# A decoder layer with a selective scan: the adds of the scan's products three steps behind, a ring of four for them, and one scratch place for squares

### Which function is being tuned?

```python
x = layernorm(x + attention_1(x))            # 16 heads of 32, one key head, causal
x = layernorm(x + scan(ctx, z=x))
x = layernorm(x + block_2(x))                # block_2 has its own residuals

def scan(c, z):                              # c: 4 x 512 x 256
    u = silu(causal_conv4(c @ in_proj.T) + conv_b)          # 512 channels
    dt_low, Bm, Cm = split(x_proj @ u)                      # 16, 16, 16
    dt = softplus(dt_proj @ dt_low + dt_proj_b)
    for t:                                                  # 16 states n per channel
        state[d, n] = state[d, n] * exp(dt[d] * A[d, n]) + dt[d] * u[d] * Bm[n]
        y[d] = sum_n state[d, n] * Cm[n]
    return (y + D * u) * silu(z)

def block_2(h):                              # 16 query heads, 4 key heads of 128
    q, k, v = rmsnorm(h) @ (q_w, k_w, v_w)
    q, k = rope(rmsnorm(q)), rope(rmsnorm(k))               # squares summed over 128
    h = h + causal_attention(q, k, v) @ o_w
    return h + top2_of_8_experts(rmsnorm(h))
```

### Which lines change?

The ring of products (hc) has four places instead of three, and TensorE adds step i - 3 in slot i instead of i - 2. With it the finish of a chunk moves from slot 2 of the next chunk to slot 3, the two adds made up for move from slot 3 to slot 4, and at the end of a row three adds are left over instead of two. GpSimd waits for the add of step i - 4 instead of i - 3. The scratch tile that takes the squares (sqj, of which only the sums along it are used) has one place instead of two, so that ScalarE's squares of a tile wait until those of the tile before, not of the one before that, are written.

```diff
--- before.py
+++ after.py
@@ -52,7 +52,7 @@
 
 
 SLOTS, CHUNKS = 3, 12
-RING, AHEAD = 3, 4
+RING, AHEAD, HRING, LAG = 3, 4, 4, 3
 STEPS = NS * NC
 SKIP = 2
 SHARED = 2 * (H2 - SKIP) + KV * NT
@@ -178,7 +178,7 @@
         den, rden = rb("den", [P, 2, NT]), rb("rden", [P, 2, NT])
         mx1, nmx1b = rb("mx1", [P, 2, 2]), rb("nmx1b", [P, 2, 2])
         den1, rden1b = rb("den1", [P, NT, 4, 4]), rb("rden1b", [P, NT, 4, 4])
-        sqj = rb("sqj", [P, 2, 512])
+        sqj = rb("sqj", [P, 512])
         ssq, rms = rb("ssq", [P, NT, 4]), rb("rms", [P, NT, 4])
         stat, mv, rstd = rb("stat", [P, NT, 6]), rb("mv", [P, NT, 2]), rb("rstd", [P, NT])
         rs2 = rb("rs2", [P, NT, 2])
@@ -193,7 +193,7 @@
         bcr = rb("bcr", [P, RING, 2, T])
         dA = rb("dA", [P, AHEAD, T])
         dBu = rb("dBu", [P, 2, T])
-        st, hc = rb("st", [P, RING, T]), rb("hc", [P, RING, T])
+        st, hc = rb("st", [P, RING, T]), rb("hc", [P, HRING, T])
 
 
         k2T = kv2[:, 0, :].rearrange("p (h t) -> p h t", h=KV)
@@ -489,22 +489,22 @@
                         else:
                             wait1(dtp_out, NC)
                     wait1(hc_ok, i + 1)
-                    ya_ps.by(mm(ps[:, 7, :], ident[:], hc[:, i % RING, :], start=(n == 0), stop=(n == NS - 1)))
+                    ya_ps.by(mm(ps[:, 7, :], ident[:], hc[:, i % HRING, :], start=(n == 0), stop=(n == NS - 1)))
 
                 def slot(i):
                     if i is None:
                         return
                     c, n = divmod(i, NS)
-                    if c == 0 or n < 2 or n > 3:
-                        if i >= 2:
-                            add(i - 2)
-                    elif n == 3:
+                    if c == 0 or n < LAG or n > LAG + 1:
+                        if i >= LAG:
+                            add(i - LAG)
+                    elif n == LAG + 1:
                         for k in range(2):
                             add(NS * c + k)
 
                 def end():
-                    add(STEPS - 2)
-                    add(STEPS - 1)
+                    for i in range(STEPS - LAG, STEPS):
+                        add(i)
 
                 return come_in, x_dbl, delta, slot, end
 
@@ -926,10 +926,10 @@
                 hidden_out(1)
                 for t in range(NT):
                     wait(k2_ps, t + 1)
-                    if t >= 2:
-                        wait(ksq, t - 1)
+                    if t:
+                        wait(ksq, t)
                     for g in range(KV):
-                        ins = go(sqj[:, t % 2, g * D2:(g + 1) * D2], ps[:, KBANKS[t], g * D2:(g + 1) * D2], ACT.Square,
+                        ins = go(sqj[:, g * D2:(g + 1) * D2], ps[:, KBANKS[t], g * D2:(g + 1) * D2], ACT.Square,
                                  accum_out=ssq[:, t, g:g + 1])
                     ksq.by(ins)
                     if t + 2 < NT:
@@ -953,9 +953,9 @@
                         n = NT * c + t
                         wait(q2_ps, n + 1)
                         wait(*((qrms, NT * (c - 1) + t + 1) if c else (krms, t + 1)))
-                        wait(*((qsq, n - 1) if n >= 2 else (ksq, NT)))
+                        wait(*((qsq, n) if n else (ksq, NT)))
                         for g in range(G2):
-                            ins = go(sqj[:, n % 2, g * D2:(g + 1) * D2], ps[:, t, g * D2:(g + 1) * D2], ACT.Square,
+                            ins = go(sqj[:, g * D2:(g + 1) * D2], ps[:, t, g * D2:(g + 1) * D2], ACT.Square,
                                      accum_out=ssq[:, t, g:g + 1])
                         qsq.by(ins)
 
@@ -1153,7 +1153,7 @@
                             fold(c + 1, n - 3)
                         if n == 3 + NF:
                             inputs(c + 1)
-                    if n == 2 and c:
+                    if n == LAG and c:
                         finish(c - 1)
 
                 return taps, absolute, fold, inputs, finish, slot
@@ -1432,9 +1432,9 @@
                     c, n = divmod(i, NS)
                     pool.wait_ge(bc_in[i % RING], r * (16 * per_row(RING, i)) + 16 * uses(RING, i))
                     wait1(scan_ok, i + 1)
-                    if i >= RING:
-                        wait1(ya_ps, i - RING + 1)
-                    hc_ok.by(tt(hc[:, i % RING, :], st[:, i % RING, :], bcr[:, i % RING, 1, :], ALU.mult))
+                    if i >= HRING:
+                        wait1(ya_ps, i - HRING + 1)
+                    hc_ok.by(tt(hc[:, i % HRING, :], st[:, i % RING, :], bcr[:, i % RING, 1, :], ALU.mult))
 
                 return slot
 
```

### Where does the old version spend its time?

How to read it: one execution, slowest core, us unless ns; L and a number is a source line. 1 busy time by engine, 2 the same in 40 slices (tenths; PEclk the granted TensorE clock), 3 DMA queues, 4 the chain that set the end, 5 groups by cost and what they waited for, 6 DMA issues and landing times. The chain is left out here.

```text
span 2556.7 us, 31382 instructions
## 1 busy us (share of the span) xinstructions
PE 2200.0 (86%) x8143; PEld 1149.3 (45%) x8143; DVE 1440.0 (56%) x2383; ACT 1070.7 (42%) x3031; POOL 630.1 (25%) x620
## 2 busy tenths in 40 slices
PE   4776788989998889899988898999789996699994
PEld 1332244544543445445434454454345554455552
DVE  3699865766477557664775666647743332311113
ACT  1554236444465354443643644436434443122221
POOL 0244321323212213232122222221220000133332
PEclk9788799999989999999899999999989998799997
DMA  4344312333422113334222133433211001743335
GB/s 140 141 156 151 130 51 74 124 107 118 163 92 75 65 62 132 99 133 147 92 80 71 58 124 107 140 133 100 75 50 33 34 1 46 252 114 66 67 66 156
DMA packets 99887, 257.33 MB, mean 101 GB/s; under 512 B 13312, under 2 KB 14848, under 8 KB 99024
## 3 DMA queue, kind: packets, MB, share of 16 engines
q1 hardware_dynamic: 90960, 234.69, 27.5%
q0 software_dynamic: 8736, 20.45, 4.3%
HBM read 230.85 MB, written 24.79 MB: 100 GB/s over the span
## 5 line engine op out<-in xcount | busy, mean ns | idle before, releaser
L1437 POOL TENSOR_TENSOR hc<-st,bcr 128x512 f32<-128x512 f32 x256 | 360.6, 1408 | 1069.3 <-DVE st L1147 913.1
L1147 DVE TENSOR_TENSOR_SCAN st<-dA,dBu 128x512 f32<-128x512 f32 x256 | 342.9, 1340 | 31.1 <-ACT dA L836 1.5
L492 PE MATMUL ps<-hc,ident 128*128 128x512 f32 x512 | 295.6, 670 | 60.8 <-POOL hc L1437 38.3
L454 PE MATMUL ps<-wring,xT 128*128 128x512 f32 x768 | 343.9, 598 | 1.7 <-ACT xT L920 1.7
L454 PE MATMUL ps<-wring,attnT 128*128 128x512 f32 x640 | 281.7, 596 | 11.6 <-DVE attnT L1173 6.3
L454 PEld LDWEIGHTS ps<-wring,xT 128*128 128x128 f32 x768 | 144.4, 191 | 181.9 <-issue 179.7
L674 PE MATMUL ps<-kv,qT 128*128 128x512 f32 (+3 forms) x512 | 183.6, 478 | 39.5 <-ACT prob L969 36.6
L836 ACT ACTIVATE dA<-dtv,a_neg 128x512 f32<-128x512 f32 x256 | 184.8, 726 | 63.8 <-DVE st L1147 63.8
L449 PE MATMUL ps<-ident,prob 128*128 128x128 f32 x1280 | 199.1, 284 | 12.9 <-ACT prob L969 7.1
L1142 DVE TENSOR_TENSOR dBu<-du,bcr 128x512 f32<-128x512 f32 x256 | 204.1, 797 | 6.2 <-DVE qrot L1272 0.7
L1644 PE MATMUL ps<-wgu,xT 128*128 x624 | 202.1, 468 | 4.5 <-issue 2.4
(11 more groups left out here) (201 smaller groups left out, 3030.6 us busy)
## 6 DMA issues: line engine op xcount, KB each, us to landing
bcr<-bc_scratch SPq DMA_DIRECT2D x256, 512.0 KB, 3.7
wring<-in_qw SPq DMA_DIRECT2D x16, 1024.0 KB, 5.0
wring<-in_ow SPq DMA_DIRECT2D x16, 1024.0 KB, 6.8
wgu<-in_wgu SPq DMA_DIRECT2D x8, 1408.0 KB, 7.1
wring<-in_kvw SPq DMA_DIRECT2D x8, 1024.0 KB, 8.7
xT<-in_xT SPq DMA_DIRECT2D x4, 1024.0 KB, 6.8
wring<-in_wo SPq DMA_DIRECT2D x4, 1024.0 KB, 7.1
wring<-wq_scratch SPq DMA_DIRECT2D x4, 1024.0 KB, 8.7
```

What stands on the lines that cost most here:

```text
L454: last = mm(dst, lhs(k), rhs(k), start=(k == 0), stop=(k == n - 1))
L492: ya_ps.by(mm(ps[:, 7, :], ident[:], hc[:, i % RING, :], start=(n == 0), stop=(n == NS - 1)))
L1147: scan_ok.by(nc.vector.tensor_tensor_scan(st[:, i % RING, :], dA[:, i % AHEAD, :], dBu[:, i % 2, :], 0.0, ALU.mult, ALU.add))
L1437: hc_ok.by(tt(hc[:, i % RING, :], st[:, i % RING, :], bcr[:, i % RING, 1, :], ALU.mult))
```

### How fast was the old version?

| what | value |
|---|---|
| median of 3 runs | 2560.22 us (2559.69 to 2561.51) |
| the profiled execution, its own time | 2558.54 us |
| its span in the profile | 2556.7 us |
| TensorE busy | 2200.0 us (86%) |
| VectorE busy | 1440.0 us (56%) |
| ScalarE busy | 1070.7 us (42%) |
| GpSimd busy | 630.1 us (25%) |
| granted TensorE clock, mean, as a share of full | 0.936 |

### Did it help?

About level: a run takes 0.37% less time than it did.

| | median us (lowest to highest) | ratio to the kernel before (95%) |
|---|---|---|
| before, beside it | 2560.57 (2559.11 to 2566.22) | |
| the change | 2551.79 (2543.69 to 2556.56) | 0.9963 (0.9951 to 0.9975) |

The change is faster by 0.37%, about 9 us. The profiled execution took 2543.69 us and was the fastest of the six; its span is 2541.9 us.

A forecast was written before the change was run, and what follows sets the result against it. It took VectorE to bound row 0 and the matrix engine rows 1 to 3. Sum: 2560 - 1 (row 0) - 9 (waits in rows 1 to 3) + 3 (row ends) = 2553 us, range 2543 to 2562.

The forecast's parts named there:

- its two sources: TensorE's adds (L492) in rows 1 to 3: waits of 7.0 us for products and 11.9 us for the finish.
- the next waits for ScalarE's exponentials: TensorE in rows 1 to 3: waits of 27.4 and 24.5 us before, expected to take some of the gain back.
- that both waits in rows 1 to 3 give back half: Adds at L492: of 18.9 us waited for products and the finish, half, 9 us, is gained.
- Row 0 gives back 1 us: Row 0's attention, bounded by VectorE: of 31.4 us of TensorE's waits for products, 1 us is gained.
- Three adds at the end of a row cost 3 us: Row ends: three adds instead of two before y is complete, partly hidden, 3 us lost over four rows.
- The squares cost nothing: One scratch place for squares: no visible cost, as ScalarE sits idle 188.3 us ahead of them, waiting for the projection.
- The way to be slower: Row 0: VectorE's moved finish stalls some 2 us at each of three borders, 2568 us in all; slower given 0.15.

The follow-up runs named there:

- the borders alone: Against the change's kernel: adds two steps behind inside a chunk, last add in slot 1, finish still in slot 3, first adds in slot 4; 2541.47 us, ratio 0.9933.
- the second profile: The kernel of the change, unaltered, run once more beside the kernel before; 2547.39 us, ratio 0.9971 (0.9960 to 0.9982).

### Why was the prediction right, and where a step of it failed?

The prediction said 2553 us, faster, and the change took 2551.79 us, against 2560.57 us before. The place of the gain (rows 1 to 3, where TensorE sets the pace) was right, and one of its two sources was wrong.

**The main cause: the borders of the chunks.** The 16 adds of a chunk (L492) sum into one PSUM bank; behind the last of them VectorE takes y out (the finish, L1133), and only then may TensorE make the first adds of the next chunk. TensorE used to meet these first adds ahead of the output projection (L454 on attnT), while VectorE had not yet got to the finish, and stood still until it had. The kernel before at the first such border of row 1 (start, duration, engine, line; in brackets the idle time and what ended it):

```profile
521.67 4.03 PE L454 MATMUL ps<-wring,xT 128*128 128x512 f32 x9
...
528.32 0.72 DVE L1133 SCALAR_TENSOR_TENSOR uc<-uc,dskip,ps 128x512 f32<-128x512 f32 x1
...
529.17 3.60 PE L492 MATMUL ps<-hc,ident 128*128 128x512 f32 x4 [3.48 <-DVE uc L1133]
...
532.57 9.72 PE L454 MATMUL ps<-wring,attnT 128*128 128x512 f32 x22
```

The kernel after at the same border:

```profile
522.54 3.60 PE L454 MATMUL ps<-wring,xT 128*128 128x512 f32 x8
...
525.98 13.90 PE L454 MATMUL ps<-wring,attnT 128*128 128x512 f32 x32
...
532.71 0.74 DVE L1133 SCALAR_TENSOR_TENSOR uc<-uc,dskip,ps 128x512 f32<-128x512 f32 x1
...
549.35 1.94 PE L492 MATMUL ps<-hc,ident 128*128 128x512 f32 x4
```

Before, TensorE stood 3.48 us in front of the adds while the projection behind them could have run. After, it goes from one projection into the next, the finish (at 532.71) falls into that time, and the first adds come behind it (at 549.35) without a wait. In slots (the places in an engine's program for the 64 steps of a row's scan) the first adds still come one behind the finish; what is new is that this slot lies behind the projection. The Trainium skill, page "PSUM — Partial Sum Buffer", section "Engine vs sequencer instructions", says that matmuls start and complete in program order; the trace agrees, for the projection (L454) starts only behind the adds, at 532.57. Rows 1 to 3 held 11.9 us of such waits, 10.4 of them at this border of each row and the rest at the next, and all of them went. With the finish and the first adds moved by a slot and the adds otherwise two steps behind as before, the kernel took 2541.47 us, ratio 0.9933 (0.9920 to 0.9946), and rows 1 to 3 took 10.3 us less. With TensorE's first adds moved and VectorE's finish left where it was, the ratio was 0.9951 (0.9938 to 0.9965). With the ring of four and the one scratch place but the old order it was 0.9992 (0.9981 to 1.0003). As forecast, the next waits for ScalarE's exponentials took some back: they grew from 27.4 to 31.1 us and from 24.5 to 26.1 us in the change.

**The step that failed: that both waits in rows 1 to 3 give back half.** The prediction put the 7.0 us for products and the 11.9 us for the finish into one sum and halved it to 9 us. Rows 1 to 3 came out 13.2 and 10.0 us shorter in two profiles, but taking the 7.0 us away was no gain. With adds three steps behind and the borders left alone, rows 1 to 3 took 2.7 us longer and the whole 1.0028 (1.0016 to 1.0039) of the time before. The kernel before at the first wait for a product in row 1:

```profile
428.55 1.01 PE L449 MATMUL ps<-ident,prob 128*128 128x128 f32 x6
430.48 1.12 PE L492 MATMUL ps<-hc,ident 128*128 128x512 f32 x2 [0.92 <-POOL hc L1437]
432.23 0.65 PE L449 MATMUL ps<-ident,rden 128*128 128x128 f32 x4 [0.62 <-ACT turned L1009]
433.49 0.65 PE L449 MATMUL ps<-ident,prob 128*128 128x128 f32 x4 [0.62 <-ACT prob L969]
433.98 2.32 PE L697 MATMUL ps<-turned,kv 128*128 128x512 f32 x8
```

The kernel after at the same place:

```profile
426.64 1.01 PE L449 MATMUL ps<-ident,prob 128*128 128x128 f32 x6
430.31 0.65 PE L449 MATMUL ps<-ident,rden 128*128 128x128 f32 x4 [2.67 <-ACT turned L1009]
431.57 1.11 PE L449 MATMUL ps<-ident,prob 128*128 128x128 f32 x4 [0.61 <-ACT prob L969]
432.48 3.40 PE L697 MATMUL ps<-turned,kv 128*128 128x512 f32 x8
```

The wait for the product (0.92 us), the add (1.12 us) and the wait for ScalarE's copy (0.62 us) make 2.66 us, and after the change the copy alone is waited for 2.67 us. The add had stood in a gap that ScalarE's copy sets. Three steps behind, there is no add to be done there yet: the gap stays as long, and the add has to be done elsewhere. Three of the six waits for products in rows 1 to 3 (0.92 us each) are of this kind. At the other three (1.39 or 1.40 us) time did come back, with adds three steps behind and the old borders 0.73 us in row 1 (6.34 instead of 7.07 us between two groups of L697). In all, TensorE's idle time in rows 1 to 3 fell by 3.8 us in that kernel, and its matmuls took 6.5 us longer.

**And the clock takes more.** Behind the unbroken gap the same matmuls took 1.11 us instead of 0.65 and 3.40 instead of 2.32. Busy time and granted clock (0.69) of the kernel after in that stretch, and of the kernel before (1.00):

```profile
430.30:435.80 5.50, 4.87 (x17) 3.20 (x18) 2.79 (x3) 4.56 (x11) 2.91 (x2) 0.69 0.58 188
```

```profile
432.20:436.20 4.00, 3.35 (x17) 2.33 (x18) 2.79 (x3) 4.00 (x11) 2.72 (x2) 1.00 0.54 184
```

So part of the stretch ran at the lower of the two levels, 1.2 GHz, where the kernel before ran it at 2.4 GHz throughout. Ahead of it TensorE had stood idle for 2.67 us in one piece. The Trainium skill, page "TensorE: Matmul & The Clock Gate", section "Loop structure matters more than you think", gives a long DMA wait between matmuls as the case in which TensorE goes cold; this stretch agrees in kind, with a wait for ScalarE of 2.67 us. From the matmuls that end this gap to the start of the second group of L697 behind them every row took 6.14 us before and 7.51 to 7.83 us with adds three steps behind: over three rows 4.9 and 4.4 us more in the change, and 4.3 us more with the old borders, where it makes up the greater part of the 6.5 us above. The clock of whole runs points the same way: its median was 0.935 (twice) and 0.931 in the kernels with adds three steps behind in every row, and 0.936 to 0.938 in the others and in the kernel before beside them.

**Row 0 gives back 1 us: it gave none.** The scan of row 0, which has only that row's first attention beside it, took 1.1 and 2.2 us longer. That VectorE bounds it was right: with the change in row 0 alone, 24.2 us of TensorE's waits for products went, 24.1 us of waits for ScalarE came, and the whole took 1.0000 (0.9992 to 1.0009) of the time before. The length of row 0 goes with how long VectorE waits for the last add of a chunk before it can finish. Its wait in row 0 of the kernel before, of the change and of the kernel with the borders alone (total us, times, longest):

```profile
DVE uc L1133 <- PE ps L492: 4.4, 1, 4.4
```

```profile
DVE uc L1133 <- PE ps L492: 6.4, 2, 5.1
```

```profile
DVE uc L1133 <- PE ps L492: 2.5, 1, 2.5
```

Row 0 took 230.7, 231.8 and 228.1 us in these three. Less that wait, it lasts 225.4 to 226.3 us in all eight profiles.

**Three adds at the end of a row cost 3 us: about right.** The last adds of each of rows 1 to 3 took 1.88 us before, when there were two, and 2.74 us in the change, with three. VectorE's wait for y at L1133 in rows 1 to 3 was 11.1 us before, and 13.6 us with adds three steps behind and the borders left alone; in row 0 it went from 4.4 to 5.1 us, 3.2 us in all. In the change itself rows 1 to 3 show 10.5 us, against 7.9 us with the borders alone, 2.6 us more. The number of adds is not all that sets this wait: with the first adds alone moved it was 11.1 us, with two adds at the end.

**The squares cost nothing: right.** With the ring and the scratch place alone the ratio was 0.9992 (0.9981 to 1.0003).

**The way to be slower** was VectorE's finish waiting some 2 us for the last add at each of three borders of row 0, 2568 us in all (the stalls and the 3 us for longer tails add up to 2569). It came in part: the waits for y in row 0 grew from 4.4 to 6.4 us and in the second profile to 7.5 us, with stalls ahead of the row's end of 1.3 us at one border the first time, and of 2.0 and 0.2 us at two the second time.

That the sum came within 1.2 us was in part luck: the waits for products did not give their half, those at the borders gave more than theirs, row 0 lost where it was to gain, and some 2.5 us ahead of the scan's first product, which no term foresaw and no run explains, went as well. By the intervals the whole change (0.9951 to 0.9975, and 0.9960 to 0.9982 again) is slower than its borders alone (0.9920 to 0.9946). Of that difference the traces place 3.7 and 4.8 us in row 0, where VectorE waits 3.9 and 5.0 us longer for y: in part at a border, where the last add comes a slot later, and in part at the end of the row, behind three adds instead of two. In rows 1 to 3 the two profiles of the change stand 2.9 us below and 0.3 us above that of the borders: the slower stretches named above don't show as a longer stage there, and the rest of the difference isn't placed.

### What carries over to other kernels?

Where an engine that works in order waits, ask what stands behind it in its program: a dependent piece of work is best put where other ready work lies between it and what it needs, and that order alone was worth 0.5 to 0.7% here. A wait is only worth taking away if the engine has something else to do at that point: in a gap that another engine sets, the next wait is longer by the same amount, and by the work that filled it. Add a wait to those just behind it, up to the next fixed point, before you count it as a gain.

### What did the runs show of the hardware?

One idle stretch of TensorE of 2.67 us had the lower clock behind it, while the same 2.66 us broken by 1.12 us of adds had not. Whether the length of the idle time or its being in one piece decides, no run separates. The kernels with adds three steps behind in rows 1 to 3 (the change, its second profile, and that with the old borders) show it at this place in each of the three rows: the eight passes of L697 behind it took 3.28 to 4.01 us, against 2.32 us in all three rows of every other kernel. Adds three steps behind with the old borders, from 424 to 445 us:

```profile
432.59 0.65 PE L449 MATMUL ps<-ident,rden 128*128 128x128 f32 x4 [2.66 <-ACT turned L1009]
...
434.76 3.41 PE L697 MATMUL ps<-turned,kv 128*128 128x512 f32 x8
```

The borders alone, from 420 to 434 us:

```profile
425.78 1.12 PE L492 MATMUL ps<-hc,ident 128*128 128x512 f32 x2 [0.92 <-POOL hc L1437]
427.52 0.65 PE L449 MATMUL ps<-ident,rden 128*128 128x128 f32 x4 [0.61 <-ACT turned L1009]
...
429.27 2.32 PE L697 MATMUL ps<-turned,kv 128*128 128x512 f32 x8
```
